# A decoder layer on eight cores: own attention by token blocks, and other orders and queues for the first loads

## The edit

Seven things are changed together. (1) The prefix's block 1 of x, the vectors and the roles are loaded from ScalarE's queue, the rest from SyncE's. (2) wk comes in four row blocks with a semaphore each, and the prefix's k projection goes row by row. (3) The first norm of the own chunk stays joint while the prefix's goes by block. (4) The first quarter of the copy, of the share and of the mix has semaphores of its own. (5) Own attention goes by token block over all four channel groups, with states, carries and fades laid out by block, from k and v to the second norm, the return and the gate. (6) The ScalarE step `above` (a Relu) is replaced by a subtract-and-max on VectorE in `args`. (7) The lists of steps are new; several tiles share memory with others than before. The change of the step lists is shown for VectorE alone, up to the first cross attention.

```diff
-            load_x(PREFIX)
-            sp.dma_start(vecs[:, :, :], ...).then_inc(vec_in, 16)
-            sp.dma_start(role[:, :], role_in).then_inc(role_here, 16)
-            load_w("wk", wk, wk_t)
+            sp.dma_start(xres[PREFIX][:, 0, :], x[PREFIX, :, :][0:P, :]).then_inc(x_in[PREFIX][0], 16)
+            for k in range(C):
+                sp.dma_start(wk[:, k, :], wk_t[k * P:(k + 1) * P, :]).then_inc(wk_in[k], 16)
             load_w("wv", wv, wv_t)
             load_x(OWN)
...
+            act.dma_start(xres[PREFIX][:, 1, :], x[PREFIX, :, :][P:T, :]).then_inc(x_in[PREFIX][1], 16)
+            act.dma_start(vecs[:, :, :], vecs_in.rearrange("p (n c) -> p n c", c=C)).then_inc(vec_in, 16)
+            act.dma_start(role[:, :], role_in).then_inc(role_here, 16)
...
+            def project_by_rows(b, s, w, p, src):
+                need_drained(pe, b, s, p)
+                for k in range(C):
+                    pe.wait_ge(wk_in[k], 16)
+                    if k == 0:
+                        pe.wait_ge(first_mix, 1)
+                    else:
+                        after(pe, "mix" + s, k // 2, b)
+                    for j in range(2):
+                        c = 2 * p + j
+                        last = pe.matmul(paired(b, s, p)[:, j, :], w[:, k, c * P:(c + 1) * P], src[:, k, :],
+                                         start=(k == 0 and j == 0), stop=(k == C - 1 and j == 1))
...
+        def slot_of(b, n):
+            return slot[n] if b == PREFIX else xslots[:, n, :, :, :]
+        def projected(b, s, n):
+            return paired(b, s, n) if b == PREFIX else block_bank(s, n)
...
         def by_block(norm, b):
-            return b == OWN and norm >= 3
+            return norm >= 2 if b == OWN else norm == 1
...
+                elif name == "ainit":
+                    ...
+                    dve.memset(own_fade[:, n, :, 0:1], 0.0)
+                    dve.tensor_copy(xslots[:, n, 0::2, :, 0], xstates[:, n - 1, :, :, P] if n else sum_carry[:, :, :]).then_inc(done["ainit"], 1)
...
                 elif name == "args":
                     after(dve, "gap", n, b)
-                    for j in range(2):
-                        c = 2 * n + j
-                        last = dve.tensor_scalar(fade[n][:, j, now], slot[n][:, 2, j, now], ew[:, c:c + 1], None, ALU.min)
+                    for j, c in enumerate(chunks_of(b, n)):
+                        dve.tensor_scalar(fade_of(b, n)[:, j, tokens], slot_of(b, n)[:, 2, j, tokens], ew[:, c:c + 1], None, ALU.min)
+                        last = dve.tensor_scalar(slot_of(b, n)[:, 1, j, tokens], slot_of(b, n)[:, 2, j, tokens], vecs[:, FIRST, c:c + 1], -NEW_CAP,
+                                                 ALU.subtract, ALU.max)
...
-                elif name == "above":
-                    ...
-                        last = act.activation(slot[n][:, 1, j, now], slot[n][:, 2, j, now], ACT.Relu, bias=cap_less_first[:, c:c + 1])
...
     DVE_STEPS = steps("""
-        ... fin0.0 fin1.0 pinit0.1 carry0.0 pmax0.1 gap0.1
-        mixv1.1 carry1.0 stat4.0 stat5.0 pinit1.1 aggr2.0 args0.1 veps2.0 pmax1.1 nmr2.0 gap1.1 den0.1 nv0.1
-        args1.1 num0.1 rw0.0 part0.1 rw1.0 nv1.1 den1.1 num1.1 part1.1 sq0.1 stat7.0 sq1.1 fin0.1 fin1.1
-        stat6.0 aggr3.0 veps3.0 stat4.1 stat5.1 nmr3.0 aggr2.1 veps2.1 nmr2.1 norm2.1 rw0.1 xfront1.0
-        xfront0.0 xin1.0 stat6.1 aggr6.1 veps6.1 xin0.0 nmr6.1 xkeep1.0 xkeep0.0 xinit0.1 rw1.1 xin0.1
+        ... fin0.0 fin1.0 mixv0.1 mixv1.1
+        stat5.0 stat4.0 pinit0.1 aggr2.0 carry1.0 veps2.0 pmax0.1 nmr2.0 carry0.0 pkeep0.1 gap0.1 pinit1.1
+        ainit0.1 args0.1 pmax1.1 den0.1 rw0.0 nv0.1 rw1.0 num0.1 gap1.1 part0.1 args1.1 sq0.1 fin0.1 stat7.0
+        stat6.0 stat4.1 aggr4.1 aggr3.0 veps4.1 ainit1.1 veps3.0 nmr4.1 nmr3.0 den1.1 nv1.1 xfront0.0 rw0.1
+        num1.1 xfront1.0 part1.1 xin0.0 stat6.1 aggr6.1 xkeep0.0 veps6.1 sq1.1 nmr6.1 fin1.1 xin1.0 stat5.1
+        xkeep1.0 aggr5.1 xinit0.1 veps5.1 xin0.1 ...
```

More of the change, by code:

```diff
@@ L170, in decoder_layer @@
         slot = [slots[:, :, 2 * p:2 * p + 2, :] for p in range(PAIRS)]
-        fade = [sb(f"fade{p}", 2, T + 1) for p in range(PAIRS)]
+        fade_flat = sb("fade", TB * C * (P + 1))
+        fade = [fade_flat[:, p * 2 * (T + 1):(p + 1) * 2 * (T + 1)].rearrange("p (j t) -> p j t", j=2) for p in range(PAIRS)]
+        own_fade = fade_flat[:, :].rearrange("p (n c t) -> p n c t", n=TB, c=C)
         states = states_flat[:, 0:2 * C * (T + 1)].rearrange("p (a c t) -> p a c t", a=2, c=C)
@@ L213, in decoder_layer @@
         ctx_in = [sem(f"ctx_in{b}") for b in range(CHUNKS)]
-        w_in = {n: sem(f"{n}_in") for n in ("wr", "wk", "wv", "wo")}
+        w_in = {n: sem(f"{n}_in") for n in ("wr", "wv", "wo")}
+        wk_in = [sem(f"wk_in{k}") for k in range(C)]
         staged = [sem(f"staged{n}") for n in range(N_WEIGH)]
@@ L231, in bank_uses @@
                 return [("wkvrows", t) for t in range(TB)]
+            if kind(s) == "rows":
+                return [("wkvrows", number(s))]
             return []
@@ L312, in block_bank, with chunks_of, width, fade_of @@
             return bank_of(OWN, s, t)[:, :].rearrange("p (c t) -> p c t", c=C)
+        def chunks_of(b, n):
+            return range(2 * n, 2 * n + 2) if b == PREFIX else range(C)
+        def width(b):
+            return T if b == PREFIX else P
+        def slot_of(b, n):
+            return slot[n] if b == PREFIX else xslots[:, n, :, :, :]
+        def fade_of(b, n):
+            return fade[n] if b == PREFIX else own_fade[:, n, :, :]
+        def states_of(b, n):
+            return st[n] if b == PREFIX else xstates[:, n, :, :, :]
+        def projected(b, s, n):
+            return paired(b, s, n) if b == PREFIX else block_bank(s, n)
+        def z_columns(b, n):
+            return zt[b][:, pair(n), 1:T + 1] if b == PREFIX else zt[b][:, :, 1 + n * P:1 + (n + 1) * P]
+        def rows_free(eng, norm, b, t):
+            if b == OWN and norm == 2:
+                after(eng, "res3_", t, PREFIX)
+            elif b == OWN and norm == 3:
+                for p in range(PAIRS):
+                    after(eng, "keys", p, PREFIX)
         def xslot(k, t):
@@ L325, in normed @@
         def normed(n, b):
-            return wkv_rows[b] if n == 2 else own_rows if by_block(n, b) and n == 3 else z[b]
+            if b == OWN and by_block(n, b) and n < 4:
+                return own_wkv_rows if n == 2 else own_rows
+            return wkv_rows[b] if n == 2 else z[b]
         block = ctx.enter_context(nc.Block())
@@ L415, in step @@
                     for p in range(PAIRS):
-                        after(pool, "v", p, OWN)
+                        after(pool, "rw", p, PREFIX)
                     pool.wait_ge(pre_act, 3)
@@ L478, in step @@
                     norm = TURNS[name]
-                    if by_block(norm, b):
+                    if b == OWN and by_block(norm, b):
                         turn, m = turn_step(norm, b, n)
                         after(pe, turn, m, b)
-                        if name == "zffn":
+                        if name != "keys":
                             need_drained(pe, b, name, n)
@@ L526, in step @@
                                 last = pe.transpose(bank_of(b, name, t)[:, c * P:(c + 1) * P], zt[b][:, c, 1 + t * P:1 + (t + 1) * P], ident[:, :])
+                    last.then_inc(done[name], 1)
+                elif name == "rows":
+                    need_drained(pe, b, "wkvrows", n)
+                    after(pe, "fin", n, b)
+                    for c in range(C):
+                        last = pe.transpose(bank_of(b, "wkvrows", n)[:, c * P:(c + 1) * P], z_columns(b, n)[:, c, :], ident[:, :])
                     last.then_inc(done[name], 1)
@@ L615, in table, with share @@
                     loaded.append(sets[0])
-            def share(name, tm, dst, p, src):
+            def share(name, tm, dst, p, src, b):
                 for j in range(2):
+                    if j == 0 and p == 0 and dst is mixk[PREFIX]:
+                        act.wait_ge(first_copy, 1)
+                    else:
+                        after(act, ZCOPY[b], p, b)
                     last = act.activation(dst[:, 2 * p + j, :], src[:, j, :], ACT.Copy, scale=vecs[:, tm, 2 * p + j:2 * p + j + 1])
+                    if j == 0 and p == 0 and dst is mixk[PREFIX]:
+                        last.then_inc(first_share, 1)
                 last.then_inc(done[name], 1)
@@ L637, in step @@
                     after(act, "nmr", n, b)
+                    rows_free(act, norm, b, t)
                     act.activation(normed(norm, b)[:, t, :], norm_rows(norm, b, t), ACT.Identity, scale=rstd[b][:, t:t + 1],
@@ L641, in step @@
                     act.wait_ge(vec_in, 16)
-                    after(act, ZCOPY[b], n, b)
-                    share("sharek", TM_K, mixk[b], n, paired(b, "zin", n))
+                    share("sharek", TM_K, mixk[b], n, zt[b][:, pair(n), now], b)
                 elif name == "zown":
```

(64 more changed lines are left out.)

209 lines of the change are left out of this document (122 added, 87 removed).

## The computation

```python
x = x + attn(layernorm(x), Wk, Wv, Wr, Wo, tm_k, tm_v, tm_r, time_decay, time_first, ln_g, ln_b)
x = x + wkv2(w, u, layernorm(x), ctx)               # x, ctx: 4 x 512 x 512
x = x + ffn(layernorm(x))                           # silu(g) * u, 1408 wide, ternary weights

def attn(x, ...):
    xs = x moved on by one token
    xk, xv, xr = (x * tm + xs * (1 - tm) for tm in (tm_k, tm_v, tm_r))
    k, v, r = xk @ Wk.T, xv @ Wv.T, sigmoid(xr @ Wr.T)
    wkv = _wkv(time_decay, time_first, k, v)
    return (r * (layernorm(wkv) * ln_g + ln_b)) @ Wo.T

def step(carry, kv):                                # of _wkv, one token
    aa, bb, pp = carry
    qt = max(pp, kt + u); e1 = exp(pp - qt); e2 = exp(kt + u - qt)
    out = (e1 * aa + e2 * vt) / (e1 * bb + e2)
    pp_new = max(pp - exp(w), kt)
    f1 = exp(pp - pp_new); f2 = exp(kt - pp_new)
    return (f1 * aa + f2 * vt, f1 * bb + f2, pp_new), out
```

## Baseline

| quantity | value |
|---|---|
| median of 3 executions | 135.9 us (135.03 to 137.2) |
| the profiled execution's own time | 136.42 us |
| its span on the slowest core | 134.6 us |
| spans of the 8 cores | 132.1 to 134.6 us |
| busy PE / DVE / ACT / POOL | 91% / 76% / 72% / 21% of the span |
| mean granted clock of the cores | 0.978 to 0.994 |
| HBM read | 15.24 MB |

### One profiled run, no edit

How to read it: one execution, slowest core, us unless ns; L and a number is a source line. 1 busy time by engine, 2 the same in 40 slices (tenths; PEclk the granted TensorE clock), 3 DMA queues, 4 the chain that set the end, 5 groups by cost and what they waited for, 6 DMA issues and landing times.

```text
span 134.6 us, 2174 instructions; the slowest of 8 cores (132.1 to 134.6 us)
## 1 busy us (share of the span) xinstructions
PE 122.4 (91%) x696; PEld 101.7 (76%) x696; DVE 102.5 (76%) x241; ACT 97.5 (72%) x193; POOL 28.5 (21%) x42
## 2 busy tenths in 40 slices
PE   5977999999999999999999999794999999999930
PEld 5976888888789873479874655793999999989810
DVE  3588688999999999999534859849565867677740
ACT  3049939998979999996799778957564875873500
POOL 2226719729021500002660200110001000000000
PEclk9999999999999999999999999999599999999996
DMA  3599999966899998979989760000000000000102
GB/s 110 80 257 357 231 351 336 307 261 236 186 424 370 331 395 284 372 270 350 394 278 396 310 236 0 0 0 5 0 0 0 0 7 0 0 0 7 71 7 83
DMA packets 8973, 24.58 MB, mean 183 GB/s; under 512 B 1024, under 2 KB 2048, under 8 KB 8960
## 3 DMA queue, kind: packets, MB, share of 16 engines
q1 hardware_dynamic: 8960, 24.41, 52.4%
HBM read 15.24 MB, written 0.52 MB: 117 GB/s over the span
## 4 chain that ended last, share of the span: by engine, by line
DVE 32%; PE 32%; ACT 10%; DMA 10%; issue 9%; SPq 2%; POOL 2%; DVEq 0%; POOLq 0%
PE bank L575 15%; DMA t_xres<-in_x 10%; PE dacc L584 8%; DVE t_states L1008 3%; DVE t_slots L841 3%; DVE t_stats L865 3%; PE bank L535 3%; DVE t_states L947 3%; DVE t_slots L942 3%; DVE t_slots L912 2%; ACT t_zt L711 2%; DVE t_states L933 2%; DVE t_slots L954 2%; POOL t_rstd L407 2%; PE bank L491 2%
## 5 line engine op out<-in xcount | busy, mean ns | idle before, releaser
L407 POOL TENSOR_TENSOR t_rstd<-t_veps,t_minus_half 128x2 f32<-128x2 f32 (+1 forms) x9 | 5.9, 656 | 61.1 <-DVE t_veps L877 61.1
L476 PEld LDWEIGHTS dacc<-t_ident 128*128 128x128 f32 x106 | 14.7, 220 | 3.0 <-POOL t_minus_half L383 1.5
L476 PE MATMUL dacc<-t_ident 128*128 128x128 f32 x106 | 15.2, 305 | 1.5 <-POOL t_minus_half L383 1.5
L464 PE MATMUL bank<-t_mixk,t_wk 128*128 128x256 f32 x64 | 14.5, 382 | 1.0 <-DMA t_wk<-in_wk_t 0.8
L575 PE MATMUL bank<-t_z,t_gate 128*128 128x256 f32 x80 | 13.7, 296 | 1.5 <-DVE t_z L1037 1.5
L535 PE MATMUL bank<-t_wo,t_mixk 128*128 128x512 f32 x32 | 14.4, 597 | 0.6 <-DVE t_mixk L976 0.6
L464 PEld LDWEIGHTS bank<-t_mixk,t_wk 128*128 128x128 f32 x64 | 12.0, 190 | 3.2 <-DMA t_wk<-in_wk_t 0.9
L464 PE MATMUL bank<-t_mixv,t_wv 128*128 128x256 f32 x64 | 14.1, 379 | 0.0
L575 PEld LDWEIGHTS bank<-t_z,t_gate 128*128 128x128 f32 x80 | 11.9, 202 | 2.1 <-issue 1.7
L575 PE MATMUL bank<-t_z,t_up 128*128 128x256 f32 x80 | 13.5, 293 | 0.0
L464 PEld LDWEIGHTS bank<-t_mixv,t_wv 128*128 128x128 f32 x64 | 12.1, 190 | 1.6
(11 more groups left out here) (147 smaller groups left out, 262.8 us busy)
## 6 DMA issues: line engine op xcount, KB each, us to landing
t_stage<-in_gate_t SPq DMA_DIRECT2D x4, 704.0 KB, 9.0
t_gate<-t_stage SPq DMA_DIRECT2D x4, 704.0 KB, 6.1
t_stage<-in_up_t SPq DMA_DIRECT2D x4, 704.0 KB, 6.8
t_up<-t_stage SPq DMA_DIRECT2D x4, 704.0 KB, 6.1
t_stage<-in_down_t SPq DMA_DIRECT2D x3, 768.0 KB, 7.2
t_down<-t_stage SPq DMA_DIRECT2D x3, 768.0 KB, 5.6
t_xres<-in_x SPq DMA_DIRECT2D x4, 256.0 KB, 7.9
t_wk<-in_wk_t SPq DMA_DIRECT2D x1, 1024.0 KB, 9.0
```

The source lines that it names most:

```text
L407: pool.tensor_tensor(rstd[b][:, ts], veps[b][:, ts], minus_half[:, ts], ALU.pow).then_inc(done["pow"], 1)
L464: last = pe.matmul(paired(b, s, p)[:, j, :], w[:, k, c * P:(c + 1) * P], src[:, k, :], start=(k == 0), stop=(k == C - 1))
L476: pe.matmul(dacc[0][:, 0:P], ident[:, :], ident[:, :], start=True, stop=True).then_inc(done["warm"], 1)
```

## On the chip

New time over old: 1.0211, so slower.

| quantity | before | after |
|---|---|---|
| median of 10 executions each | 136.09 us | 138.34 us |
| ratio, 95% interval | 1 | 1.0211 [1.0163, 1.0259] |
| the profiled execution's own time | 136.42 us | 139.0 us |
| median of the 8 cores' spans | 132.8 us | 135.4 us |
| mean granted clock of the cores | 0.978 to 0.994 | 0.956 to 0.985 |

A forecast was written before the change was run, and what follows sets the result against it. VectorE was taken to set the pace from 39 to 62 us, and the end to move with block 0. Terms 0.3 + 5.5 + 2 - 2 - 1, about 5 us, gave 131.0 us, 80% range 127.5 to 135.5.

The forecast's parts named there:

- the early part gives little, 0.3 us: Start of the kernel, to the own x at 17.22 us: wk's row blocks give back up to 1 us, counted as 0.3 us.
- The block order's term: Own attention on VectorE: block 1's half need no longer precede block 0, so some 5.5 us leave block 0's path.
- a shorter chain behind it: Norm, return and gate after own attention: work by single blocks shortens block 0's chain by about 2 us.
- The move of `above` to VectorE costs 2 us: Own attention's four passes: a second VectorE minimum costs 1.5 to 2.5 us in all, about 2 ahead of block 0.
- The PE term: Block 1 must fit its deferred work into the holes; 1 us of PE waiting for it is taken as loss.
- the strongest other side: FFN: holes unfilled, block 1 6 to 7 us late, PE waits with lowered clock: 137 us; slower by over 2% 0.12.

## Looking back

### Why the prediction was wrong

The forecast was 131.0 us, 5 us faster. The kernel takes 138.34 us, 2.1% slower [1.6%, 2.6%].

**The main cause: the vectors and roles went to a second queue and came late, and VectorE waits for them in order.** The vectors are 18 KB of small parameters, the roles 1.5 KB that tell a core its place in its pair. Issued from ScalarE's queue beside the row blocks of wk, the roles take 6.8 to 9.3 us to land, where they took 2.5 to 3.8 us ahead of wk on SyncE's queue. VectorE begins the constants that are made from them at 9.13 us instead of 7.04 (median of the cores), and the new order has put the first norm behind the constants, so PE stands idle for 6.5 us on the slowest core, and is then granted 0.50 of full speed from 13.4 to 17.7 us. The first scan comes at 19.8 us instead of 15.0, and the FFN at 96.1 instead of 93.2. With both x blocks, vectors and roles issued ahead of wk again and nothing else changed, the kernel took 135.51 us (0.997 of before, interval 0.9929 to 1.0011); with vectors and roles alone moved back, 136.43 us (0.995, interval 0.9902 to 0.9999). The same split of the loads made alone on the kernel before took it from 136.09 to 141.30 us (1.035).

**The step that failed first: "the early part gives little, 0.3 us".** The forecast looked only at wk and the own x as what the early part waits for, and put no price on the move to the other queue. It didn't ask who waits for the vectors and roles, nor what stands behind them in VectorE's list. A term of +0.3 us of gain was a loss of 4.8 us at the first scan. The norm's place is some 3 us of it: with the loads as changed, but the first norm ahead of the constants, the scan came at 16.8 us and the kernel took 137.34 us, 1.0 us less. But that place doesn't protect by itself: the kernel before has the norm ahead of the constants, and with the loads split its first scan came 4.5 us late. Also wk was the last thing that the projection waited for only on 2 of the 8 cores before; on the others it was VectorE's mix of x, the projection's other input. With the small loads put back, the projection starts 0.5 us sooner and the first scan 0.45 us later, since the new list lets it wait behind a step that needs the own x. So the term gives nothing even then.

**The block order's term was too large: the forecast took 5.5 us off block 0's path and 2 us off the chain behind, 7.5 us in all, against about 4.4 us at its best point and 1.7 to 1.9 us at the FFN.** The mechanism is there: on one core own attention of block 0 ends 4.4 us sooner after the first scan. But the 2 us of a shorter chain behind it are not there; the chain gives back 2.7 us on the way. Block 1's product slows GpSimd's power of block 0 (1.46 us instead of 0.56), and a table load for block 1's tanh holds ScalarE for about 1 us. The second norm's statistics stand behind the prefix's third norm, where VectorE waits 1.28 us for PE; that this costs the chain anything is not shown. And even the 1.7 us are not the block order's alone: with the Relu put back on ScalarE the FFN starts 78.12 us after the first scan on the core that gave 78.06 before. The Trainium skill ("SBUF — State Buffer", section "Who interferes with whom") has it that a VectorE instruction with two SBUF inputs shares a port with GpSimd; the trace agrees, with 1.46 us beside such a product and 0.56 without. A reordering of VectorE, PE and GpSimd that put block 0's chain further ahead made it no better: 1.004 [1.0002, 1.0085] of before, against 0.997 [0.9929, 1.0011] with the given order, and at the least 78.04 us from first scan to FFN instead of 76.35. The work taken out had stood in waits for ScalarE.

**"The move of `above` to VectorE costs 2 us" had the size of the work right and the sign wrong.** This is the Relu of ScalarE that became a subtract-and-max on VectorE. Moved back to ScalarE, it took 2.2 us off VectorE and put 4.2 us on ScalarE; the kernel went from 0.997 to 1.013 of before, and the least way from first scan to FFN from 76.35 to 78.12 us. Four steps of ScalarE changed their order with it, so the sign is shown for the two together. VectorE was nearly solid from 39 to 62 us, and that was read as: every microsecond of its work is one of the path. But the path alternates with ScalarE, which is nearly solid there too (21.8 of 23 us).

**The PE term and the strongest other side.** The forecast took 1 us of PE waiting for block 1, and for a slower outcome 137 us with block 1 late in the FFN. From FFN to the end the kernel takes 39.3 us, 39.5 before: that didn't happen. The outcome was slower by another way, which the forecast didn't have among its rivals.

**Once the loads are put right, the gain still doesn't reach 2%.** The first scan is then at 15.5 us (15.0 before), the FFN 1.0 us sooner than before, the time 0.6 us less, within its interval of no change. Part of it goes to a new limit: ScalarE unpacks streamed FFN weights at fixed places in its list, and being earlier it waits for them (3.2 us on one core), and VectorE for ScalarE (2.2 us). Where it doesn't wait the way from first scan to FFN is 76.35 us; over the cores it is up to 77.48 us, and with only vectors and roles moved back up to 80.35 us, on the core that was then the slowest. Not tried: those steps moved back. How much of the time that would give stays open.

### What to carry to other kernels

Before a load moves to another queue, ask which in-order list waits for it and what stands behind that wait: the 1.5 KB of roles beside a megabyte of weights took 9.3 us, as long as one of its 256 KB blocks, and that wait cost more than the reordering of the 76 us of work behind it gained. Look at each core: the roles landed at different times, and the slowest core sets the time, not the median. A stretch in which two engines are both nearly solid and feed each other isn't bound by either alone; take the cost of a moved operation from both lists. And carry a gain made in mid-kernel through every later step of the same chain: 4.4 us won at one point were 1.7 us some 35 us later.

### What the hardware showed that was not expected

- Over all traces and cores a transfer of 1.5 KB took 2.4 to 4.0 us ahead of wk in the same queue, and 6.2 to 10.5 us from another queue beside it. x's block of 256 KB, issued first on that queue, took 5.7 us on one core.
- GpSimd's power of one column took 0.56 us with a VectorE product of 128 x 1024 behind it and 1.46 us beside that product.
- PE's idle time early on cost clock too. On the slowest core after PE stood idle from 6.88 to 13.39 us, and its granted clock was 0.50 from 13.39 to 17.7 us and 1.00 from 19.7 us on; its k projection, 32 matmuls, took 7.87 us there and 7.07 us on three other cores. With the loads split on the kernel before, the same 32 matmuls took 7.15 us on the cores that kept the full clock and up to 10.06 us on a core with 0.50 from 15.6 to 19.5 us.
